# A fused attention and local transformer kernel: residual plus output bias summed in DRAM, and six output groups moved beside the first block's norm

## The chip, the cores and the metric

The kernel runs on the 8 cores of one Trainium2 chip. Each core computes one of the 8 batch rows (2048 tokens of width 1024); nothing is exchanged between cores. The metric is device time in microseconds of the slowest core, the median of several executions.

## What is computed

A first layer of dense causal attention whose scores are multiplied by a table of the distance, then a layer norm; then two local layers (window 512) with a gated feed-forward part, then a last norm (left out here: the inner parts of the two layers).

```python
x = L0_attn_x                                   # (8, 2048, 1024) float32
q, k, v = heads(x @ Wq), heads(x @ Wk), heads(x @ Wv)      # 16 heads of 64
scores = einsum('bhqd,bhkd->bhqk', q, k) * rel_emb[clip(|i - j|, 0, 16)]
attn = softmax(causal(scores) / sqrt(64))
ctx = einsum('bhqk,bhkd->bhqd', attn, v)
x1 = layernorm(x + (ctx @ Wo + bo))             # the part that the change touches
y = x1
for l in range(2):                              # window 512, 8 heads of 64
    y = y + local_attention(shift_token(y) @ wqkv[l]) @ wo[l]
    h = layernorm(shift_token(y)) * lg[l] + lb[l]
    a, g = split(h @ w1[l] + b1[l])
    y = y + (a * gelu(g)) @ w2[l] + b2[l]
out = layernorm(x1 + y)
```

## The kernel before

One list, TIMELINE, is made from numbers: `put(at, kind, n, i, j)` files a step under a due time, the list is sorted, and each of the five engine programs walks through it and issues its part of every step. So the due times set only the order on each engine; an engine waits for semaphores alone. A step's due time is no time: an engine with nothing to wait for runs ahead.

**Stage 1, dense attention.** 288 groups of scores (step U, L635; 36 for each of 8 pairs of heads), each followed by an exponential on ScalarE (L1194), for groups on the diagonal a causal mask on GpSimd (L1415, L1419), and the product with the values (step X, L654). The projections for the next pair (steps DQ, DK, L593; DV, L589) are woven between them. x for all projections is loaded at the start by GpSimd's software queue in four blocks of 2 MB, cast to bfloat16 on the way (L1383), with the first pair's weights. The weights of each later pair (wqk, L1372, two pairs ahead of use in the ring, issued when the pair before begins) go through the same queue, and so do the 82 casts of the local layers' weights from DRAM to DRAM (step PC, L1437 and L1440), one for every three score groups. GpSimd issues these DMAs between its masks, in order.

**Stage 2, output projection and first norm.** 16 chunks of 128 tokens (ch). For each: two halves of ctx @ Wo (step OP, L721), added by VectorE to the residual (L1043); statistics (L1S, L1051 and L1054), root on ScalarE (L1R, L1253), shift (L1N, L1059), norm (L1A, L1261), store to x1spill (L1O, L1626, on SyncE). Chunks 0 to 5 stand in stage 1; their residual is loaded by SyncE behind score group 149 (LDA half 0: L1565 for chunks 0 to 3, L1567 for 4 and 5), which waits until half of the dense groups are through. Chunks 6 to 11 are loaded when stage 1 ends (L1571, L1573), 12 to 15 later, in the first local block (LDS, L1618), into room that other tables leave. The bias bo is added by GpSimd with DMAs that accumulate into the residual in SBUF (step AB, L1432): six behind score group 174, the first of which waits for L1565 and L1567; ten in the first local block. VectorE's additions wait for these.

**Stage 3, local blocks.** Eight blocks of 512 tokens (four for each layer). Block 0 of the first layer runs in the same stretch as stage 2: transposes (TH, L741), values (V, L757), queries and keys (QK, L768) with rotations and norms, scores and context (S, L796; AV, L814; CN on VectorE, L1100 to L1111), output (WO, L829, L1119), then the shifted rows are copied within SBUF by SyncE (XS, L1682 to L1691), statistics (ST, L1125), root (RS), norm (AP, L1135 and L1137), transposes of the normed rows (TN, L741, copied out at L1332). From block 1 on, each block's attention is woven into the feed-forward part of the block before (F, L858 and L879). Block 1's values use weights from SyncE's queue (LDW, L1647), behind the transposed loads TD (L1672), behind the load of b2 (LDB, L1635), which waits for the store of chunk 15, since b2 takes that chunk's room. CB (L1504) is a cast copy of the stored chunks for the next blocks. B2 is the addition of b2 on GpSimd (L1540).

Of the kernel before, what the change touches and what calls it, by code (L numbers as in the profile page):

```python
# [14 lines left out]
S = 2048  # L15
# [127 lines left out]
class Sig:  # L143
# [115 lines left out]
ROW_GAP = 3.0  # L259
FIRST_LOCAL = D0 + 7 * NU + 21.3  # L260
# [17 lines left out]
def timeline():  # L278
# [64 lines left out]
    for ch in range(12):  # L343
        put(D0 + 4 * NU + 30 + 8 * ch if ch < 6 else start + 28.3 + 0.6 * (ch - 6), "AB", 0, ch)
    for j in range(4):
        put(start + 25, "LDS", 0, 12 + j)
        put(start + 34.3 + 0.6 * j, "AB", 0, 12 + j)
    for ch in range(16):
        for dh in range(2):
            g = 2 * ch + dh  # L350
            if ch < 4:
                at = D0 + 7 * NU + 9.5 + 1.0 * g
            elif ch < 6:
                at = D0 + 7 * NU + 22 + 2 * (g - 8)
            else:
                at = start + 33 + g - 12
            put(at, "OP", 0, ch, dh)
        put(at + 0.2, "L1S", 0, ch)
        put(at + 1.5, "L1R", 0, ch)
        put(at + 2.3, "L1N", 0, ch)  # L360
        put(at + 3.0, "L1A", 0, ch)
        put(at + 4.2, "L1O", 0, ch)
    put(start - 3, "ONES", 0)
    put(start + 57.2, "LDB", 0)
    put(3 * PHASE + 2, "LDB", 4)
    for n in range(8):
# [12 lines left out]
        else:  # L379
            put(FIRST_LOCAL + (0, 48, 56.5)[n] if n < 3 else 6 if n == 3 else base - 2 * PHASE + 24, "CB", n)  # L380
            for i in range(4):
                put(FIRST_LOCAL + 58 + 0.1 * i if n == 1 else base - 48 + 5 * i, "TD", n, i)
# [15 lines left out]
        for i in range(4):  # L398
# [5 lines left out]
            put(base + 57.9 + 0.1 * i, "B2", n, i)  # L404
# [6 lines left out]
    for n in range(8):  # L411
        base = PHASE * n
        for s, u in enumerate(FSLOTS):
            put(base + s - 9 if n or s >= 10 else FIRST_LOCAL + 53.4 + 0.1 * s, "LDF", n, s)
# [616 lines left out]
def vector_out(k, e, v, t):  # L1031
    i = 2 * t.i + t.j
    e.wait_ge(*(k.s.made.at(BANK_NO[t]) if i < EARLY_OUT else k.s.op.at(i)))
    if t.j == 0:
        if t.i < 12:
            e.wait_ge(*(k.s.ld_bo0.at(5) if t.i < 6 else k.s.ld_bo1.at(11)))
        else:
            e.wait_ge(*(k.s.ld_bs0, k.s.ld_bs1, k.s.ld_bs2, k.s.ld_bs3)[t.i - 12].at(t.i))
# [383 lines left out]
def gpsimd_bias_rows(k, e, v, ch):  # L1422
    if ch < 12:
        if ch in (0, 6):
            e.wait_ge(*x_ready(k, 0).at("a") if ch == 0 else x_ready(k, 2).at("b"))
        if ch in (0, 6):
            e.wait_ge(*x_ready(k, 1).at("a" if ch == 0 else "b"))
# [367 lines left out]
```

## Time and profile before

| | |
|---|---|
| median of 3 runs | 2079.31 us (2078.56 to 2081.32) |
| the profiled execution | 2085.1 us, span 2083.6 us (core 3, the slowest; the others from 2072.0) |
| mean granted TensorE clock, core 3 | 0.963 |
| busy: TensorE / VectorE / ScalarE / GpSimd | 1852.9 / 895.7 / 996.6 / 584.8 us |
| DMA: software queue q0, hardware queue q1 | 79.31 MB, 239.56 MB |

All times below are of core 3 and count from the span's start. q0 is GpSimd's software queue, q1 is SyncE's. The row of each engine on the page gives its busy share in tenths in 40 equal slices of 52.1 us. Sizes of DMA packets count the bytes written; a cast from float32 reads twice as many.

### The profile page before, as it was taken

The page shows a single profiled execution, that of the slowest core. Times are in us where ns is not written, and L with a number is a line of the kernel's source. Part 1 is how long each engine was busy: PE and PEld are TensorE (multiplying, and loading weights), DVE is VectorE, ACT ScalarE, POOL GpSimd, SP SyncE. Part 2 cuts the span into 40 slices and gives each one's busy share as a digit, 9 for nine tenths or more (in the row PEclk, how much of TensorE's full clock was granted, in tenths as well). Part 3 has the DMA queues.
Part 4 walks back from the last instruction along what each step waited for, and adds up shares of the span by engine and source line. Part 5 has one row for each costly group of instructions (what it writes and reads, how often), then busy time and mean ns, then how long its engine had stood idle before and what let it go on. Part 6 is the DMA issues. An engine that isn't in the chain of part 4 may idle for free.

```text
span 2083.6 us, 29950 instructions; the slowest of 8 cores (2072.0 to 2083.6 us)
## 1 busy us (share of the span) xinstructions
PE 1852.9 (89%) x9112; PEld 777.1 (37%) x9112; DVE 895.7 (43%) x1488; ACT 996.6 (48%) x1191; POOL 584.8 (28%) x617
## 2 busy tenths in 40 slices
PE   6899998487977589999999999999999999999996
PEld 2333332122322233443443344344344344434442
DVE  2444433243455534515435343552544533545322
ACT  0477777388653237327525623723633561472310
POOL 4334333343133033124214312221312422331100
PEclk9999999798897899999999999999999999999998
DMA  9389999999647874454765766677568456634752
GB/s 132 61 112 104 110 127 133 130 135 124 121 132 182 198 186 117 140 194 138 174 195 155 171 190 181 151 210 225 144 173 235 139 157 195 204 97 129 207 153 98
DMA packets 148348, 320.79 MB, mean 154 GB/s; under 512 B 45442, under 2 KB 50306, under 8 KB 145252
## 3 DMA queue, kind: packets, MB, share of 16 engines
q1 hardware_dynamic: 134724, 239.56, 39.0%
q0 software_dynamic: 13472, 79.31, 28.7%
q8 instruction: 82, 1.34, 0.3%
q14 instruction: 70, 0.57, 0.1%
HBM read 340.43 MB, written 74.98 MB: 199 GB/s over the span
## 4 chain that ended last, share of the span: by engine, by line
PE 69%; ACT 10%; issue 7%; DVE 6%; DMA 3%; another core or an unknown queue 2%; SPq 1%; POOL 1%; ACTq 0%; DVEq 0%; POOLq 0%
PE PS L858 21%; PE PS L879 15%; PE PS L654 6%; PE PS L768 5%; PE PS L593 4%; PE PS L635 3%; PE PS L814 3%; PE PS L829 2%; PE PS L757 2%; PE PS L589 2%; ACT M L1194 2%; PE PS L796 2%; ACT M L1203 2%; PE PS L741 1%
## 5 line engine op out<-in xcount | busy, mean ns | idle before, releaser
L858 PE MATMUL PS<-M 128*128 128x512 bf16 (+1 forms) x2752 | 653.0, 382 | 4.0 <-ACT M L1344 2.2
L858 PEld LDWEIGHTS PS<-M 128*128 128x128 bf16 (+1 forms) x2752 | 260.5, 99 | 316.7 <-issue 40.0
L1194 ACT ACTIVATE M<-PS,DS 128x1024 bf16<-128x1024 f32 (+1 forms) x288 | 297.3, 1064 | 134.7 <-DVE PS L956 74.6
L879 PE MATMUL PS<-M 128*128 128x512 bf16 (+1 forms) x1408 | 331.9, 380 | 0.0
L1146 DVE SCALAR_TENSOR_TENSOR M<-PS,COL,M 128x512 bf16<-128x512 f32 (+1 forms) x176 | 130.5, 748 | 269.6 <-PE PS L858 145.8
L1529 POOL TENSOR_TENSOR M<-M,MSK 128x256 bf16<-128x256 bf16 (+1 forms) x152 | 141.1, 928 | 327.4 <-ACT M L1312 327.4
L1312 ACT ACTIVATE M<-PS,LMX 128x1024 bf16<-128x1024 f32 (+3 forms) x152 | 158.8, 1045 | 141.1 <-PE PS L796 135.4
L879 PEld LDWEIGHTS PS<-M 128*128 128x128 bf16 (+1 forms) x1408 | 137.2, 98 | 168.9 <-issue 28.2
L654 PE MATMUL PS<-M 128*128 128x512 bf16 (+3 forms) x640 | 169.0, 368 | 32.8 <-POOL M L1415 30.3
L593 PE MATMUL PS<-M 128*128 128x512 bf16 x512 | 144.8, 393 | 24.9 <-DMA M<-xB 19.3
L1513 POOL TENSOR_TENSOR M<-M 128x512 bf16<-128x512 bf16 x64 | 70.6, 1103 | 326.4 <-DVE M L1066 260.2
L635 PE MATMUL PS<-M 64*128 64x512 bf16 (+7 forms) x880 | 113.8, 310 | 45.5 <-ACT M L1194 44.5
L1344 ACT ACTIVATE M<-PS,COL 128x512 f32<-128x512 f32 (+1 forms) x176 | 114.0, 684 | 83.3 <-PE PS L858 82.1
L1540 POOL TENSOR_TENSOR M<-M 128x1024 f32<-128x1024 f32 x32 | 74.2, 2348 | 273.0 <-DVE M L1137 240.4
L768 PE MATMUL PS<-M 128*128 128x512 bf16 x512 | 122.5, 382 | 16.4 <-DVE M L1077 14.7
L1162 DVE TENSOR_TENSOR M<-M,PS 128x512 f32<-128x512 f32 x64 | 41.8, 689 | 187.1 <-PE PS L879 187.1
L956 DVE TENSOR_TENSOR PS<-PS,GNT 128x288 f32<-128x288 f32 (+1 forms) x96 | 53.0, 553 | 125.7 <-PE PS L635 125.2
L1066 DVE CAST M<-PS 128x512 bf16<-128x512 f32 x64 | 44.3, 692 | 144.7 <-PE PS L768 144.7
L635 PEld LDWEIGHTS PS<-M 64*128 64x128 bf16 x880 | 34.0, 94 | 164.0 <-issue 163.8
L1332 ACT ACTIVATE M<-PS,COL 128x512 bf16<-128x512 f32 x64 | 49.6, 778 | 90.3 <-PE PS L741 90.1
L654 PEld LDWEIGHTS PS<-M 128*128 128x128 bf16 x640 | 51.3, 100 | 106.2 <-issue 72.4
L796 PE MATMUL PS<-M 64*128 64x512 bf16 (+1 forms) x448 | 57.8, 305 | 37.1 <-ACT M L1312 37.1
(114 smaller groups left out, 2099.5 us busy)
## 6 DMA issues: line engine op xcount, KB each, us to landing
M<-wfB SPq DMA_DIRECT2D x520, 256.0 KB, 3.3
wfB<-wfH POOLq DMA_DIRECT2D x64, 512.0 KB, 27.1
M<-wlB SPq DMA_DIRECT2D x64, 512.0 KB, 5.4
wlB<-wlH POOLq DMA_DIRECT2D x16, 512.0 KB, 17.5
M<-boH POOLq DMA_DIRECT2D x16, 512.0 KB, 15.3
M<-TrigH SPq DMA_DIRECT2D x8, 1024.0 KB, 7.3
x1spill<-M SPq DMA_DIRECT2D x16, 512.0 KB, 4.2
xmid<-M SPq DMA_DIRECT2D x16, 512.0 KB, 5.6
```

The lines of the kernel that those rows point to most:

```text
L593: mm = e.matmul(k.gbank(g), w, v.XB[:, c, 512 * t.i:512 * t.i + 512], start=c == 0, stop=c == 7)
L635: mm = e.matmul(s[:, 512 * h + lo:512 * h + hi], v.K[p % 2][rows, 128 * piece.c:128 * piece.c + 128], q[rows, at:at + hi - lo], start=True ...
L654: mm = e.matmul(k.bank(2, h)[:, piece.q:piece.q + piece.hi - piece.lo], v.V[p // 4][:, piece.c, p % 4, 64 * h:64 * h + 128], v.A[:, n % 7, ...
L768: mm = e.matmul(k.gbank(g), w[:, c, side, :], v.HT[:, c, :], start=c == 0, stop=c == 7)
L796: mm = e.matmul(k.bank(2, h)[:, part.lo:part.hi], v.KR[rows, t.i, key:key + 128], v.Q[rows, t.i, part.lo:part.hi], start=True, stop=True)
L858: mm = e.matmul(out, w[:, c, 0:rows], v.HN[n % 2][:, c, :], start=c == 0, stop=c == 7)
L879: mm = e.matmul(k.bank(i // 2, i % 2), v.MC[0:rows, kk, 128 * i:128 * i + 128], w[0:rows, kk % 2, :], start=kk == 0, stop=kk == 21)
L1146: e.scalar_tensor_tensor(v.MC[0:rows, kk, :], k.bank(in_bank(u) // 2, in_bank(u) % 2)[0:rows, :], k.COL[0:rows, n // 4, kk:kk + 1], v.G[kk ...
L1194: e.activation(v.A[:, n % 7, :, lo:512], s[:, :, lo:512], AF.Exp, bias=v.bias[p % 2][:, u.qt:u.qt + 1]).then_inc(*k.s.prob.tick(n))
L1312: e.activation(a[:, :, lo:hi], k.ps[2][:, :].rearrange("p (h t) -> p h t", h=2)[:, :, lo:hi], AF.Exp, bias=k.LMX[:, 4 + l:5 + l], scale=8. ...
L1344: e.activation(v.G[kk % 2][lo:hi, :], k.bank(in_bank(u) // 2, in_bank(u) % 2)[lo:hi, :], AF.Gelu, bias=k.COL[lo:hi, n // 4, 22 + kk:23 + k ...
L1529: e.tensor_tensor(a, a, mask, op=ALU.mult).then_inc(*k.s.smask.tick(q))
```

## The change

- A new tensor xbo in DRAM holds the residual. Four new steps XC on SyncE copy x into it, 512 rows (2 MB) each; they wait for nothing. Their due times (12, 20, 28 and 36 groups behind the first score group) put them behind SyncE's table loads, and no step of SyncE stands between.
- All 16 bias adds (AB) go into xbo, in DRAM, in rows of 4 KB, at score groups 70, 75, ... 145. Every fourth waits for its XC.
- All loads of the residual (LDA, LDS) read xbo instead of x. LDA half 0 waits for the 16 adds as well. LDS 15 is issued when stage 1 ends, ahead of one weight load; 12 to 14 as before.
- VectorE's additions wait for the load of the residual alone.
- The due times of stage 2: chunks 6 to 12 stand 1.25 apart, earlier; chunks 13, 14 and 15 (six OP groups) stand behind WO, beside the statistics and the norm of block 0; their own statistics stand behind that norm, their root, norm and store behind the transposes TN. With them move LDB (now behind TD), CB 1, 2 and 3, the first feed-forward weights, and the addition of b2 of block 0.

```diff
+    for b in range(4):
+        put(D0 + 12 + 8 * b, "XC", 0, b)
+    for ch in range(16):
+        put(D0 + 70 + 5 * ch, "AB", 0, ch)
...
+            elif ch < 13:
+                at = start + 30 + 1.25 * (g - 12)
             else:
-                at = start + 33 + g - 12
+                at = start + 52 + 0.9 * (g - 26)
...
+        else:
+            for kind, step in (("L1S", -6.8), ("L1R", 0.2), ("L1N", 0.3), ("L1A", 0.4), ("L1O", 0.5)):
+                put(start + LAST_NORM + step + 0.2 * (ch - 13), kind, 0, ch)
...
-    put(start + 57.2, "LDB", 0)
+    put(start + LAST_NORM + 2, "LDB", 0)
...
+def gpsimd_bias_rows(k, e, ch):
+    if ch % 4 == 0:
+        e.wait_ge(*(k.s.ld_xp0, k.s.ld_xp1, k.s.ld_xp2, k.s.ld_xp3)[ch // 4].at())
+    e.dma_start(out=k.xbo[128 * ch:128 * ch + 128, :], in_=k.boH, accum_op=ALU.add,
+                max_dma_last_dim=4096).then_inc(*k.s.ld_xc.tick(ch))
...
+def sync_residual_copy(k, e, b):
+    e.dma_start(out=k.xbo[512 * b:512 * b + 512, :], in_=k.xN[512 * b:512 * b + 512, :]
+                ).then_inc(*(k.s.ld_xp0, k.s.ld_xp1, k.s.ld_xp2, k.s.ld_xp3)[b].tick())
...
 def sync_residual(k, e, half):
     if half == 0:
+        e.wait_ge(*k.s.ld_xc.at(15))
         e.wait_ge(*k.s.ctxd.at(4 * NU - 1))
-        e.dma_start(out=k.X[0], in_=k.xN[0:512].rearrange("(i p) f -> p i f", p=128)
+        e.dma_start(out=k.X[0], in_=k.xbo[0:512].rearrange("(i p) f -> p i f", p=128)
```

The order on the engines, at three places. SyncE, from its table loads on, before:

```order
L1558 DMA ROW<-rowH 128x128
L1559 DMA EYE<-EyeH 128x128
L1565 DMA M<-xN 128x4x1024
L1567 DMA M<-xN 128x2x1024
L1595 DMA M<-TrigH 128x2048
```

and with the change:

```order
L1559 DMA ROW<-rowH 128x128
L1560 DMA EYE<-EyeH 128x128
L1564 DMA xbo<-xN 32x16384 x4
L1572 DMA M<-xbo 128x4x1024
L1574 DMA M<-xbo 128x2x1024
L1604 DMA M<-TrigH 128x2048
```

The four copies stand directly behind the tables, ahead of the first wait; they go as 32 pieces of 16384 elements each. GpSimd, around the weights of the sixth pair (counted from 0), before:

```order
L1440 DMA wfB<-wfH 16x8192
L1419 TENSOR_TENSOR M<-M,MSK 128x2x256
L1437 DMA wlB<-wlH 16x16384
L1415 TENSOR_TENSOR M<-M,MSK 128x2x128
L1437 DMA wlB<-wlH 16x16384 x3
L1415 TENSOR_TENSOR M<-M,MSK 128x2x128
L1372 DMA M<-wqk 128x2048
```

and with the change (L1379 is the load of wqk, L1432 the add):

```order
L1441 DMA wfB<-wfH 16x8192
L1432 DMA xbo<-boH 128x1024
L1426 TENSOR_TENSOR M<-M,MSK 128x2x256
L1438 DMA wlB<-wlH 16x16384
L1432 DMA xbo<-boH 128x1024
L1422 TENSOR_TENSOR M<-M,MSK 128x2x128
L1438 DMA wlB<-wlH 16x16384 x2
L1432 DMA xbo<-boH 128x1024
L1438 DMA wlB<-wlH 16x16384
L1422 TENSOR_TENSOR M<-M,MSK 128x2x128
L1379 DMA M<-wqk 128x2048
```

Fifteen of the sixteen adds stand ahead of this load. VectorE from the output of block 0 (L1119) to its statistics, before:

```order
L1119 TENSOR_TENSOR M<-M,PS 128x512 x2
L1043 TENSOR_TENSOR M<-M,PS 128x512
L1119 TENSOR_TENSOR M<-M,PS 128x512 x2
L1043 TENSOR_TENSOR M<-M,PS 128x512
L1051 BN_STATS ST<-M 128x6 x2
L1054 BN_AGGR MV<-ST 128x2
L1059 SCALAR_TENSOR_TENSOR NM<-MV,RS 128x1
L1119 TENSOR_TENSOR M<-M,PS 128x512 x2
L1043 TENSOR_TENSOR M<-M,PS 128x512
L1119 TENSOR_TENSOR M<-M,PS 128x512 x2
L1043 TENSOR_TENSOR M<-M,PS 128x512
L1051 BN_STATS ST<-M 128x6 x2
```

and with the change (L1126 is the output of block 0, L1050 the addition of stage 2, L1132 the block's statistics):

```order
L1126 TENSOR_TENSOR M<-M,PS 128x512
L1066 SCALAR_TENSOR_TENSOR NM<-MV,RS 128x1
L1126 TENSOR_TENSOR M<-M,PS 128x512 x7
L1050 TENSOR_TENSOR M<-M,PS 128x512 x3
L1132 BN_STATS STL<-M 128x6
L1133 BN_STATS STL<-M 128x6
L1135 BN_AGGR MVL<-STL 128x2
```

The statistics of chunks 13 to 15 left this stretch; they stand behind the block's norm.

## Rows read from the trace of the kernel before

**Rows 1.** The page, busy tenths in 40 slices: TensorE and the DMA engines.
```profile
PE   6899998487977589999999999999999999999996
DMA  9389999999647874454765766677568456634752
```
**Rows 2.** Timelines of TensorE and GpSimd: start, length, idle before and its end.
```profile
399.20 1.01 PE L654 MATMUL PS<-M 128*128 128x512 bf16 x2 [27.99 <-POOL M L1415]
...
396.43 0.90 POOL L1432 DMA_DIRECT2D M<-boH  x1 [38.72 <-DMA M<-xN]
```
**Rows 3.** Timeline of SyncE, the last table load.
```profile
7.59 0.74 SPq L1559 DMA_DIRECT2D EYE<-EyeH  x1
```
**Rows 4.** Line L1383, the x load; TensorE's timeline, first and last of four blocks.
```profile
L1383 POOL DMA_DIRECT2D M<-xB x4: 873/882/913, 2.3 to 5.5; - x4
DMA to landing us min/median/max: 16.8/30.9/40.7
...
19.25 6.45 PE L593 MATMUL PS<-M 128*128 128x512 bf16 x16 [19.25 <-DMA M<-xB]
53.30 3.62 PE L593 MATMUL PS<-M 128*128 128x512 bf16 x16
```
**Rows 5.** DMA view, packets, MB, share of each queue: 10:16, then 360:390.
```profile
q0 software_dynamic: 742, 0.77, 88.5%
q1 hardware_dynamic: 723, 0.24, 25.2%
...
q0 software_dynamic: 185, 3.05, 89.1%
q1 hardware_dynamic: 181, 0.68, 11.7%
```
**Rows 6.** Windows (busy, clock, DMA share, GB/s); L1437 from 89 to 120; 2 KB copies.
```profile
208.00:260.00 52.00, 47.58 (x261) 16.45 (x258) 22.10 (x41) 40.27 (x46) 20.06 (x28) 1.00 1.00 110
640.00:655.00 15.00, 7.85 (x37) 3.01 (x35) 3.88 (x6) 1.59 (x2) 4.80 (x6) 0.82 1.06 210
...
DMA to landing us min/median/max: 5.4/5.6/6.1
...
M<-M SPq DMA_DIRECT2D x36, 2.0 KB, 1.9
```
**Rows 7.** One wqk load, the last cast; TensorE at pairs 6 and 7 and V0.
```profile
L1372 POOL DMA_DIRECT2D M<-wqk x1: 580/580/580, 309.9 to 309.9; - x1
DMA to landing us min/median/max: 31.1/31.1/31.1
...
L1440 POOL DMA_DIRECT2D wfB<-wfH x1: 542/542/542, 511.3 to 511.3; - x1
DMA to landing us min/median/max: 37.8/37.8/37.8
...
363.57 0.60 PE L593 MATMUL PS<-M 128*128 128x512 bf16 x2
450.03 0.60 PE L593 MATMUL PS<-M 128*128 128x512 bf16 x2
575.81 1.89 PE L757 MATMUL PS<-M 128*128 128x512 bf16 x8 [0.28 <-issue]
```
**Rows 8.** Timelines at the end of block 0, and a piece of the chain.
```profile
653.03 1.28 DVE L1043 TENSOR_TENSOR M<-M,PS 128x512 f32<-128x512 f32 x2 [10.88 <-DMA M<-boH]
699.31 1.29 DVE L1051 BATCH_NORM_STATS2 ST<-M 128x6 f32<-128x512 f32 x2
701.06 1.24 ACT L1261 ACTIVATE M<-M,NM,RS 128x1024 f32<-128x1024 f32 x1 [5.22 <-DVE NM L1059]
712.55 1.94 PE L741 MATMUL PS<-EYE,M 128*128 128x128 f32 x8 [14.14 <-DVE M L1137]
711.75 8.62 DMA x1spill<-M
736.76 3.57 PE L757 MATMUL PS<-M 128*128 128x512 bf16 x8 [10.10 <-DMA M<-wlB]
```

More of the change, by code:

```diff
@@ L259 @@
 ROW_GAP = 3.0
+LATE_STAGE = 25
+LAST_NORM = 65
 FIRST_LOCAL = D0 + 7 * NU + 21.3
@@ L342, in timeline @@
     start = FIRST_LOCAL
[L343 to L347, printed above, removed]
+    for b in range(4):
+        put(D0 + 12 + 8 * b, "XC", 0, b)
+    for ch in range(16):
+        put(D0 + 70 + 5 * ch, "AB", 0, ch)
+    for j in range(3):
+        put(start + LATE_STAGE, "LDS", 0, 12 + j)
+    put(ended + 0.3, "LDS", 0, 15)
     for ch in range(16):
@@ L379, in timeline @@
         else:
-            put(FIRST_LOCAL + (0, 48, 56.5)[n] if n < 3 else 6 if n == 3 else base - 2 * PHASE + 24, "CB", n)
+            put(FIRST_LOCAL + (0, 44, 58)[n] if n < 3 else 14 if n == 3 else base - 2 * PHASE + 24, "CB", n)
             for i in range(4):
-                put(FIRST_LOCAL + 58 + 0.1 * i if n == 1 else base - 48 + 5 * i, "TD", n, i)
+                put(FIRST_LOCAL + 64 + 0.1 * i if n == 1 else base - 48 + 5 * i, "TD", n, i)
             base -= 6.5
@@ L403, in timeline @@
             put(base + 56.3 + 0.4 * i, "AP", n, i)
-            put(base + 57.9 + 0.1 * i, "B2", n, i)
+            put(base + 57.9 + 0.1 * i if n else 4.5 + 0.1 * i, "B2", n, i)
         put(base + 52.3, "LR", n)
@@ L413, in timeline @@
         for s, u in enumerate(FSLOTS):
-            put(base + s - 9 if n or s >= 10 else FIRST_LOCAL + 53.4 + 0.1 * s, "LDF", n, s)
+            put(base + s - 9 if n or s >= 10 else FIRST_LOCAL + 57 + 0.1 * s, "LDF", n, s)
             put(base + s, "F", n, s, 0)
@@ L1034, in vector_out @@
     if t.j == 0:
[L1035 to L1038, printed above, removed]
+        if t.i in (0, 4, 6, 8):
+            e.wait_ge(*x_ready(k, t.i // 4).at("b" if t.i >= 6 else "a"))
+        elif t.i >= 12:
+            e.wait_ge(*(k.s.ld_s0, k.s.ld_s1, k.s.ld_s2, k.s.ld_s3)[t.i - 12].at(t.i))
     xc = x_chunk(k, v, t.i)[:, 512 * t.j:512 * t.j + 512]
@@ L1419, in gpsimd_tri @@
         e.tensor_tensor(pair, pair, mask, op=ALU.mult).then_inc(*k.s.tri.tick(n))
[L1422 to L1427, printed above, removed]
-        done = k.s.ld_bo0 if ch < 6 else k.s.ld_bo1
-    else:
-        e.wait_ge(*(k.s.ld_s0, k.s.ld_s1, k.s.ld_s2, k.s.ld_s3)[ch - 12].at(ch))
-        done = (k.s.ld_bs0, k.s.ld_bs1, k.s.ld_bs2, k.s.ld_bs3)[ch - 12]
-    e.dma_start(out=x_chunk(k, v, ch), in_=k.boH, accum_op=ALU.add).then_inc(*done.tick(ch))
+def gpsimd_bias_rows(k, e, ch):
[3 more added lines that the diff above has]
+                max_dma_last_dim=4096).then_inc(*k.s.ld_xc.tick(ch))
 def gpsimd_precast(k, e, l, j):
@@ L1570, in sync_residual @@
         e.wait_ge(*k.s.ctxd.at(NG - 1))
[L1571 removed]
+        e.dma_start(out=k.X[1][:, 2:4, :], in_=k.xbo[768:1024].rearrange("(i p) f -> p i f", p=128)
                     ).then_inc(*x_ready(k, 1).tick("b"))
[L1573 removed]
+        e.dma_start(out=k.X[2], in_=k.xbo[1024:1536].rearrange("(i p) f -> p i f", p=128)
                     ).then_inc(*x_ready(k, 2).tick("b"))
@@ L1580, in sync_program @@
     for t in TIMELINE:
-        if t.kind == "LDA":
+        if t.kind == "XC":
+            sync_residual_copy(k, e, t.i)
+        elif t.kind == "LDA":
             sync_residual(k, e, t.i)
@@ L1617, in sync_stage @@
         e.wait_ge(*k.s.prob.at(NG - 1))
-    e.dma_start(out=v.S3[ch - 12], in_=k.xN[128 * ch:128 * ch + 128, :]
+    e.dma_start(out=v.S3[ch - 12], in_=k.xbo[128 * ch:128 * ch + 128, :]
                 ).then_inc(*(k.s.ld_s0, k.s.ld_s1, k.s.ld_s2, k.s.ld_s3)[ch - 12].tick(ch))
```

15 lines of the change are left out of this document (6 added, 9 removed), and 4 rows, old and new, of the table DMA_SIGNALS.

## The prediction

> **What bounds the kernel now.** I read the 40 slices of the page first. TensorE is busy nine tenths or more of every slice behind the fifteenth, so what is saved or lost ahead of them reaches the end one for one; the holes are in the first slice, the eighth (364 to 416 us) and slices 12 to 14, and the DMA row is full from the fourth slice to the tenth [rows 1]. Then the list of waits, for what made these holes, and the timelines for the places. GpSimd sat 38.7 us waiting for a residual load, and through it TensorE lost 28.0 us at once waiting for a causal mask [rows 2]; at the start TensorE waited 19.3 us for the first block of x [rows 4]; before the transposes of the first local block it waited 14.1 us for VectorE [rows 8].
>
> **Part 1, the wait that goes: -28.** The first bias add (L1432) waits on GpSimd for the residual, and the masks of the dense attention stand behind it: nothing runs on GpSimd between 357.7 and 396.4, and TensorE stops from 371.2 to 399.2 [rows 2]. After the change the adds wait only for copies issued in the first microseconds, so this stall goes whole. The load into SBUF waits for the adds on SyncE instead; behind it stand only the first trig load and what follows, for the end of the dense stage, so that wait costs nothing while the adds land before then.
>
> **Part 2, four copies at the program's start: +45.** The four XC steps (2 MB each, DRAM to DRAM) have no wait in front, and SyncE has nothing else to do: they go out right behind its last table load at 7.6 us [rows 3], whatever their place in the timeline says. At that moment the GpSimd queue is fetching x and the first weights. The four blocks of x land 16.8 to 40.7 us after issues at 2.3 to 5.5, that is at 19.1 to 46.2, and TensorE starts the first of its four blocks at 19.25 and the last at 53.3: the first start has no slack at all, the last has 7.1 [rows 4]. How do two queues share the DMA engines? From 10 to 16 us they moved 742 and 723 packets, although these differ in size: one packet each in turn. Between 360 and 390, with 32 KB packets in the software queue and 4 KB ones in the other, the counts are again 185 and 181, and the bytes 3.05 against 0.68 MB [rows 5]. (Half of the software queue's packets are its 4-byte signals.) A contiguous DRAM copy goes in packets of 16384 elements, here 64 KB, while the x load goes in packets of 1 KB. By turns of one packet x all but stops until the copies are through. Their duration: a cast of 1 MB read and 0.5 MB written takes 4.8 us in the full queue (0.524 MB written at 110 GB/s) [rows 6]. A copy of 2 MB is two of these by bytes read (9.8), 2.7 by bytes moved (13): four take 39 to 52 us. An uncrowded cast landed 5.6 us after its issue, some 2 of it latency by a transfer of 2 KB, which bounds four copies (eight casts by bytes read) below by 29 us [rows 6]. I take 45; the other blocks then land as far behind as the first and cost nothing more.
>
> The Trainium skill says ("DMA: Bandwidth & Descriptors", Queues, rings and completion order) that an engine goes round its queues packet by packet, a packet having 9 to 17 descriptors. The turns agree with [rows 5], the 9 to 17 do not show there. By that rule x would come in during the copies, which is rival D. The skill also states ("HBM Reference", Specifications) some 358 GB/s for each core; 1.57 MB in 4.8 us is 327. By 358 the 16.8 MB of the copies would take 47 us, an estimate.
>
> **Part 3, sixteen adds in the full queue: +48 of waits against the 28 saved.** Six adds stood in the dense stage and ten behind it; now all sixteen stand there, between score groups 70 and 145, in the same software queue as the casts and the next pair's weights. The queue is full: a wqk load of that stage lands 31.1 us after its issue at 309.9, at 341.0, and TensorE wants it at 363.6 [rows 7]. Fifteen adds now stand ahead of it. An add into SBUF takes 2.5 us (512 KB at 210 GB/s) [rows 6]; an add into DRAM reads 0.5 + 0.5 MB and writes 0.5 MB, the bytes of a cast, so at most about 4.9. I take 4, nearer to the row with the same traffic. Then the load lands at 341 + 60 = 401, TensorE waits 37.5. The next one (wanted 57 us later: 450.0 less 28.0 less 363.6 [rows 2, 7]) has one add, twelve casts and itself behind that: 401 + 4 + 59 + 5 = 469 against 458.5, another 10. Together 48, less the 28 of part 1: **+20** for the dense stage. With 2.4 per add: 13.5 + 9 - 28 = -5.5; with 4.9: 51 + 11.6 - 28 = +35. The whole queue checks it: its last cast landed at 549.1; sixteen adds at 4 for six at 2.5 put that at 598, and the first value product, whose weights share the engines with that queue, moves from 575.8 to 595.8 [rows 7]: about even, so I add no further wait. The issue of ten more adds on GpSimd (0.9 us each) is hidden under the 32 of 52 us in which it is idle [rows 6].
>
> **Part 4, the first local block: -8.** VectorE stood idle 10.9 us up to 653.03 for the adds [rows 8]; with the bias already in x its output additions start at once: -10.9. Three chunks' statistics go behind the block's norm: 3 x (1.3 and two short steps, together 1.7) [rows 8] = -5. Against it: the copies of the shifted rows were hidden under output additions of the last chunks; now three additions (2 us) cover them, and a copy takes about 5 from issue to landing: +3. So the transposes come at 699.5 for 712.55. Behind them the last three chunks are normed and stored (three chains on ScalarE, each 1.24 us of norm [rows 8] and about 1 of root and hops to VectorE, which cannot begin before its eight transposed copies), b2 and then the next block's weights wait for that store on SyncE. Before, the store ended 720.4 and TensorE stood idle 10.1 us up to 736.76 for those weights [rows 8]. Now: 708 + 7 + a store of 3 to 8.6 + 1.4 of issues + 7.2 of load = 727 to 732. Gain 5 to 10; I take 8. TensorE waits longer there than before, and the saved 13 us shrink to that.
>
> **Sum.** 45 + 20 - 8 = +57 on a profiled execution of 2085.1 us (span 2083.6): 2142. It stands 0.3% above the median of the runs, 2079.3; so **2136**. From the ends of the terms: 29 - 5.5 - 10 = +13 to 52 + 35 - 5 = +82.
>
> **The rivals.**
> A, the other side: the copies share well (small packets, or spare bandwidth at the start) and the first block comes about 5 us late; adds cost 2.4. Then 5 - 5.5 - 8 = -8, 2071; with adds fully absorbed (under 1.5 us each, which eats just the 22.5 us of slack) 5 - 28 - 8 = -31, 2048. It decides from a start delay under 13 us. For it: the start queue carries bf16 casts, and reads alone may leave room; against it: in that stretch the two queues' shares, 88.5 and 25.2%, already fill the engines, and the packet counts are equal [rows 5]. Chance 0.12.
> B, the start is held but the adds are cheap, as into SBUF: 45 - 5.5 - 8 = +31, 2111. Chance 0.25.
> C, an add in DRAM is dearer than a cast, since each 4 KB row must be read back before it is written: at 6 us the waits are 67.5 + 13 - 28 = +53, in all +90, 2169. Chance 0.13.
> D, many small packets go for each large one, so that x comes in meanwhile. The engines' work is the same, so the last block of x still lands 39 or more late, less its slack of 7.1 (53.3 against 46.2) [rows 4]: +32 at the start, +44 in all, 2123. The Trainium skill's rule on packets, cited above, is this one; the turns of one [rows 5] speak against it. Chance 0.15.
> My forecast has the remaining 0.35.
>
> **How the numbers follow.** B, C, D and the forecast are slower by more than 0.2%, about what a measurement of this kernel can tell from no change (4 us). A is faster. B's lower end (a start delay of 29) is still +13; for terms smaller than any row gives I move 0.03 of B and 0.01 of A to "same". Faster 0.11, same 0.04, slower 0.85. The range leaves out A and the upper half of C: 2082 to 2168.
>
> **What will show it.** The first matmul: at 60 to 70 us instead of 19.3 (part 2), its wait ended by the x load. No 28 us wait for a mask, but waits of the dense projections for wqk at the sixth and seventh pair, 37 and 10 us (part 3); adds landing far behind their issue. Then no 10.9 us wait of VectorE, transposes of the first block some 13 us nearer to the scores before them, and a wait of some 15 us for the next block's weights. A first matmul before 30 us would make the forecast wrong, and so would wqk loads that land in time.

## The result, and the profile after

| | before | after |
|---|---|---|
| median of 4 runs each | 2080.26 us | 2168.25 us |
| ratio, 95% interval | | 1.0422 (1.0402 to 1.0443) |
| the profiled execution | 2085.1, span 2083.6 (core 3) | 2167.8, span 2166.3 (core 7) |

The change makes the kernel slower by 88 us; forecast were 57 (2136 us), with a range from 2082 to 2168, and the time lies just past its upper end. The direction and the three places were as written, two of the sizes were not. In a few executions, whatever the kernel, one half of the chip shows a lower clock and the time is longer (2298 us in one of the four after); the ratios are taken without them. All times of the kernel after are of core 7 of its profiled execution. The two rows of the page that answer to [rows 1]:

```profile
PE   0789887836877757999999999999999999999996
DMA  9849999999997275555565566577576655734753
```

TensorE's first slice is now empty, where it was six tenths busy; the deepest hole behind it is the ninth slice (3, then 6), and the DMA row stays at 9 from the fourth to the twelfth slice, two longer than before. From the seventeenth slice on TensorE is full: what comes late ahead of it comes late at the end. The list of waits of TensorE (total, times, longest) names what it was late for:

```profile
PE PS L600 <- DMA M<-wqk: 62.9, 3, 36.9
PE PS L600 <- DMA M<-xB: 60.3, 1, 60.3
...
PE PS L764 <- DMA M<-wlB: 15.0, 2, 12.7
...
PE PS L748 <- DVE M L1144: 13.9, 1, 13.9
...
PE PS L596 <- DMA M<-wvP: 9.8, 1, 9.8
...
PE PS L661 <- POOL M L1422: 2.9, 7, 0.6
```

The 28.0 us wait for a mask [rows 2] is gone, as forecast: L661 waits 2.9 us in all for that mask. In its place stand three waits for wqk. TensorE's timeline (start, length, idle before and its end) places them, with the fourth block of x, the first value product V0 and that of block 1, V1:

```profile
60.33 0.59 PE L600 MATMUL PS<-M 128*128 128x512 bf16 x1 [60.33 <-DMA M<-xB]
75.38 9.69 PE L596 MATMUL PS<-M 128*128 128x512 bf16 x32 [9.81 <-DMA M<-wvP]
105.69 0.59 PE L600 MATMUL PS<-M 128*128 128x512 bf16 x2
373.34 1.01 PE L600 MATMUL PS<-M 128*128 128x512 bf16 x2 [13.40 <-DMA M<-wqk]
467.57 1.01 PE L600 MATMUL PS<-M 128*128 128x512 bf16 x2 [36.94 <-DMA M<-wqk]
538.23 1.01 PE L600 MATMUL PS<-M 128*128 128x512 bf16 x2 [12.56 <-DMA M<-wqk]
665.06 0.81 PE L764 MATMUL PS<-M 128*128 128x512 bf16 x3 [2.29 <-DMA M<-wlB]
795.67 0.66 PE L748 MATMUL PS<-EYE,M 128*128 128x128 f32 x2 [13.93 <-DVE M L1144]
822.43 1.01 PE L764 MATMUL PS<-M 128*128 128x512 bf16 x2 [12.72 <-DMA M<-wlB]
```

Set against the rows of before, this is the whole account, in spans (core 7 after against core 3 before):

| place | before | after | later by | the term |
|---|---|---|---|---|
| fourth block of x [rows 4] | 53.30 | 105.69 | 52.4 | start **+52.4** (forecast +45) |
| V0 [rows 7] | 575.81 | 665.06 | 89.3 | dense **+36.9** (forecast +20) |
| V1 [rows 8] | 736.76 | 822.43 | 85.7 | first local block **-3.6** |
| end of the span | 2083.6 | 2166.3 | 82.7 | the rest **-3.0** (both: forecast -8) |

The 82.7 of the spans and the 88 of the medians differ because the profiled execution of before stood 5 us above its median, and that of after did not.

**The start.** The copies' line and the queues between 18 and 60 us (packets, MB, share of 16 engines):

```profile
L1564 SPq DMA_DIRECT2D xbo<-xN x4: 589/613/732, 6.9 to 9.0; - x4
...
DMA to landing us min/median/max: 24.1/42.0/61.4
...
q1 hardware_dynamic: 147, 6.49, 88.8%
q0 software_dynamic: 148, 0.32, 8.4%
```

147 packets of one queue and 148 of the other. In the first 99 are of 64 KB, in the second 132 are of 1 or 8 KB; the rest of both are signals of 4 bytes. The queue of x moved 0.32 MB in 42 us and all but stood still. The first copy packet ran at 13.4 us, when 678 of the 1024 packets of the first block of x were through; the other 346 took until 60. The last copy, issued at 9.0, landed 61.4 us later, at 70.4.

In the queue of x the first weights for V (wvP) stand second, ahead of the other three blocks of x. They landed at 75.0, and TensorE waited 9.8 us more. The landings of the x load, and the same products in the kernel before:

```profile
L1390 POOL DMA_DIRECT2D M<-xB x4: 873/880/907, 2.3 to 5.5; - x4
...
DMA to landing us min/median/max: 57.9/80.9/90.5
...
25.59 7.07 PE L589 MATMUL PS<-M 128*128 128x512 bf16 x32
```

So the 52.4 us have three parts: the first block is 41.1 us late (60.33 for 19.25); with wvP it is 49.8 (75.38 for 25.59), and the last block lands as late as that (95.9 for 46.2); and behind its two waits TensorE needs 9.69 us for the first 32 products in place of 7.07, with a granted clock of 0.71 from 75 to 85 us where it had 1.00 before.

**The queue of the dense stage.** The sixteen adds, the three late wqk loads (issue, then landing) and the last cast:

```profile
L1432 POOL DMA_DIRECT2D xbo<-boH x16: 832/905/1210, 234.2 to 379.6; - x16
...
DMA to landing us min/median/max: 24.4/69.2/106.6
...
L1379 POOL DMA_DIRECT2D M<-wqk x1: 583/583/583, 301.2 to 301.2; - x1
...
DMA to landing us min/median/max: 71.9/71.9/71.9
...
DMA to landing us min/median/max: 104.7/104.7/104.7
...
L1441 POOL DMA_DIRECT2D wfB<-wfH x1: 519/519/519, 600.9 to 600.9; - x1
...
DMA to landing us min/median/max: 64.6/64.6/64.6
```

The wqk load issued at 362.7 landed 104.7 us later; the corresponding one of before took 31.1 [rows 7]. The queue was emptied only at 665.4 (600.9 + 64.6, 549.1 before), just as TensorE came to V0.

**The local block.** VectorE has no wait for the adds any more (10.88 us in [rows 8]). It waits at another place, for the shifted rows. VectorE's and SyncE's timelines:

```profile
783.70 0.69 DVE L1132 BATCH_NORM_STATS2 STL<-M 128x6 f32<-128x512 f32 x1 [4.77 <-DMA M<-M]
```

```profile
775.73 4.35 SPq L1700 DMA_DIRECT2D M<-M  x1
780.18 3.14 SPq L1691 DMA_DIRECT2D M<-M  x1
...
813.35 0.33 SPq L1644 DMA_DIRECT2D M<-b2H  x1
813.77 2.20 SPq L1656 DMA_DIRECT2D M<-wlB  x3
```

Two issues of the shift copies took 4.35 and 3.14 us on SyncE, and VectorE stood 4.8 us. The output products of the block (L836) also run in one piece now (10.39 us), with the six moved groups behind them, and VectorE waits for TensorE after each one, seven times 0.2 to 1.0 us. The transposes TN came at 795.67, 130.6 us behind V0 (before: 136.7). Behind them, SyncE issued the next block's weights at 813.77, after b2, after the last store; V1 waited 12.7 us for them.

### The profile page after: what moved, and what is told of

It reads as the page before. It is cut to its first block, busy times and chain, and to the rows that moved or that the text cites. A ratio compares the mean times of both kernels' runs of the same rounds, so it can differ in the third digit from the quotient of the medians.

```text
span 2166.3 us, 29943 instructions; the slowest of 8 cores (2158.2 to 2166.3 us)
## 1 busy us (share of the span) xinstructions
PE 1857.2 (86%) x9112; PEld 777.0 (36%) x9112; DVE 895.8 (41%) x1488; ACT 996.1 (46%) x1191; POOL 584.8 (27%) x617
## 4 chain that ended last, share of the span: by engine, by line
PE 69%; ACT 10%; issue 7%; another core or an unknown queue 6%; DVE 6%; DMA 1%; SPq 0%; POOL 0%; ACTq 0%; DVEq 0%; POOLq 0%
PE PS L865 21%; PE PS L886 14%; PE PS L661 6%; PE PS L775 5%; PE PS L600 4%; PE PS L642 3%; PE PS L821 3%; PE PS L764 3%; PE PS L836 2%; PE PS L596 2%; ACT M L1201 2%; PE PS L803 2%; PE PS L748 2%; ACT M L1210 2%
## 5 line engine op out<-in xcount | busy, mean ns | idle before, releaser
L600 PE MATMUL PS<-M 128*128 128x512 bf16 x512 | 146.5, 396 | 128.9 <-DMA M<-wqk 62.9
L661 PE MATMUL PS<-M 128*128 128x512 bf16 (+3 forms) x640 | 170.0, 370 | 4.7 <-POOL M L1422 2.9
L1514 POOL TENSOR_TENSOR M<-M 128x512 bf16<-128x512 bf16 x64 | 70.5, 1102 | 319.8 <-DVE M L1073 255.1
L600 PEld LDWEIGHTS PS<-M 128*128 128x128 bf16 x512 | 41.7, 100 | 186.8 <-issue 156.6
L1408 POOL TENSOR_TENSOR M<-M 128x512 bf16<-128x512 bf16 x64 | 67.3, 1057 | 120.6 <-DVE M L910 86.6
```

Of the source, the lines that this page charges most:

```text
L600: mm = e.matmul(k.gbank(g), w, v.XB[:, c, 512 * t.i:512 * t.i + 512], start=c == 0, stop=c == 7)
L661: mm = e.matmul(k.bank(2, h)[:, piece.q:piece.q + piece.hi - piece.lo], v.V[p // 4][:, piece.c, p % 4, 64 * h:64 * h + 128], v.A[:, n % 7, ...
```

## The experiments

In each, the time stands against a kernel before run on the same chip (median 2078.46, 2079.85, 2083.66, 2082.41 and 2081.90 us in the five sessions). In the diffs a line of "..." marks what is left out.

### Is it the copies at the start, and is it the turns?

**copies_after_x**: the changed kernel, copies behind the x load.

```diff
 def sync_residual_copy(k, e, b):
+    if b == 0:
+        e.wait_ge(*k.s.ld_xb3.at())
```

> The changed kernel; only SyncE now waits for the fourth block of x before it issues the four 2 MB copies. Theory of turns (the copies' 64 KB packets take every second turn of the DMA engines from the 1 KB packets of x): the first matmul is back at 19.3 us and the fourth block starts at 53.3 as before the change, the copies then run beside a queue that nobody waits for, and the whole start term of 52 us goes: 2116 us. The waits for wqk behind the fifth, sixth and seventh pair stay at some 63 us, since casts and adds keep their places. Rival, contention in general (the copies slow down whatever they run beside): the dense projections of the first block are held up a second time, first by WV and the second wqk, and at most half of the 52 us comes back: above 2140 us.

Measured: 2126.93 us (two runs, 2122.66 and 2131.21), ratio 1.0238 (1.0147 to 1.033). It lies between the two forecasts. The start term went whole, and the first block was not held up a second time, as the rival had it: first matmul at 19.5, fourth block of x at 53.3. Of the 52.4 us, some 40 came back at the end. The rest was lost again in the queue: the list of waits shows 73.6 us for wqk where there were 62.9.

```profile
PE PS L600 <- DMA M<-wqk: 73.6, 3, 35.8
```

The copies now land up to 106 us, beside a wqk load (111.2) and the first casts, and TensorE asks for its weights 52 us sooner. The backlog is there before any add: the wqk load issued at 190.6 landed 33.8 us later, the same load of the changed kernel (issued at 242.5) after 20.1. That it grew by this sharing is the likely cause; no run shows it by itself.

**copies_1k**: the changed kernel, copies at the same place, in packets of 1 KB.

```diff
-    e.dma_start(out=k.xbo[512 * b:512 * b + 512, :], in_=k.xN[512 * b:512 * b + 512, :]
-                ).then_inc(...)
+    e.dma_start(out=k.xbo[512 * b:512 * b + 512, :], in_=k.xN[512 * b:512 * b + 512, :],
+                max_dma_last_dim=1024).then_inc(...)
```

> The changed kernel; the copies go out at the same moment, but cut to packets of 1 KB, as small as those of x. Theory of turns: x now gets every second turn of 0.1 to 0.2 us, so the first block (1024 packets) is only some 10 to 15 us late, first matmul at 30 to 35 us; the last block waits longer, as all packets of x and of the copies take the engines' time, so that 25 to 35 us of the start term stay: about 2145 us. Rival, first come first served by bytes (what was issued first is moved first, however it is cut): first matmul at 60 us again and 2168 us.

Measured: 2142.61 and 2143.99 us, ratio 1.0317 (1.0273 to 1.0362). Queues from 20 to 60 us, TensorE's first matmul and its fourth block of x (core 5):

```profile
q0 software_dynamic: 2801, 3.25, 56.4%
q1 hardware_dynamic: 2808, 2.86, 41.9%
```

```profile
20.16 1.01 PE L600 MATMUL PS<-M 128*128 128x512 bf16 x2 [20.16 <-DMA M<-xB]
...
82.94 1.01 PE L600 MATMUL PS<-M 128*128 128x512 bf16 x2 [8.25 <-DMA M<-xB]
```

The counts are equal again, 2801 against 2808; only the sizes are equal now too, and the queue of x moves 3.25 MB in 40 us in place of 0.32 in 42. The fourth block is late by 29.6 us on this core, the slowest (I had said 25 to 35), and by 14 to 31 on the others. The first is late by 1 and not by 10 to 15: 753 of its 1024 packets were through when the first copy packet ran, at 13.9 us.

First come first served falls: in both kernels the x loads are issued ahead of the copies (2.3 to 5.5 us); in the changed kernel the copies held them up all the same, and with small packets the first block comes 40 us earlier. One thing is not the same as in the changed kernel. SyncE issued the first two copies at 6.5 and 7.2 us, but the issues themselves took longer, and the third and fourth went out only at 31.4 and 69.7. It does not change the reading, since the copies' queue was never empty from 20 to 60 us and moved as many packets as that of x.

The Trainium skill ("DMA: Bandwidth & Descriptors", Queues, rings and completion order) says that an engine drains a packet, typically of 9 to 17 descriptors, from one queue before it turns to the next. The 147 against 148 of the changed kernel, with 99 packets of 64 KB on one side, leave no room for 9 small ones to each large one, so for this kernel the measurement decides. (The 2801 against 2808 alone would fit any equal number a turn.)

**copies_only**: the kernel before with nothing but the four copies at the start (the diff is the XC step of the change; nobody reads xbo).

> The kernel before, with the four copies alone at the start; nobody reads what they write, and the sixteen bias adds stay where they were. My theory: the start is late by 52 us, the first matmul at 60.3, and nothing behind it changes, the 28 us stall for the masks included: 2080 + 52 = 2132 us. Rival: the slack of the casts' queue or of the residual load swallows a part (the casts start 52 us later, but so does TensorE), then the delay would be seen at the start and not at the end: below 2120 us.

Measured: 2142.06 us, ratio 1.0311 (1.0245 to 1.0377): +64 against 52 expected. The first matmul came at 60.0. Two rows (windows of 120 to 300 us, cores 1 and 5; then busy times, granted clock, DMA share, GB/s) tell what the other 12 are:

```profile
120.00:300.00 180.00, 170.05 (x836) 56.64 (x834) 76.72 (x141) 123.97 (x137) 68.34 (x91) 0.86 0.74 97
...
120.00:300.00 180.00, 164.57 (x904) 57.42 (x903) 77.65 (x144) 137.40 (x153) 73.30 (x100) 0.98 0.86 106
```

Core 1, which set the time, was granted 0.86 of the clock there, core 5 of the same execution 0.98. Core 5 ended at 2118.9 for 2072.3 before: +46.6. At its first score group it stood 50.8 later (118.6 for 67.8), and its mask stall was 6.8 us shorter (21.6 for 28.4):

```profile
PE PS L656 <- POOL M L1417: 23.9, 7, 21.6
...
PE PS L654 <- POOL M L1415: 30.7, 7, 28.4
```

So the delay of the start passes to the end almost whole: the slack of the residual load gives back a little, as the rival had it. The lower clock put the rest on cores 0 and 1. The two other cores of their die had 0.98 like core 5. TensorE had stood idle to about 60 us on all of them; why these two were then granted less stays open.

### What do the adds cost?

**no_adds**: the changed kernel without its sixteen adds, the output bias left out.

```diff
-    for ch in range(16):
-        put(D0 + 70 + 5 * ch, "AB", 0, ch)
...
-        e.wait_ge(*k.s.ld_xc.at(15))
+        for done in (k.s.ld_xp0, k.s.ld_xp1, k.s.ld_xp2, k.s.ld_xp3):
+            e.wait_ge(*done.at())
```

> The changed kernel without its sixteen adds in DRAM: the output bias is left out of the residual, all else stays. Theory (the adds' time in the software queue makes the waits for wqk): the waits of 13, 37 and 13 us go, the stall for the masks stays away, so the value product comes 28 us nearer than before the change, late by 52 - 28 = 24 us in place of 89: 2168 - 65 = 2103 us. Rival (the 52 us by which the casts start late, or the copies, keep the queue full): wqk stays late by over 20 us and the time above 2125 us.

Measured: 2099.56 us, ratio 1.0107 (1.0063 to 1.015). No wait for wqk is left on TensorE's list, none for a mask over 0.5 us. Against its own kernel before it is 22 us slower, where the changed kernel is 88: the adds cost 66 us of them. Its last cast:

```profile
L1439 POOL DMA_DIRECT2D wfB<-wfH x1: 522/522/522, 531.2 to 531.2; - x1
...
DMA to landing us min/median/max: 46.6/46.6/46.6
```

It landed at 577.8, that of the changed kernel at 665.4, with the queue never empty in between: 87.6 us for sixteen adds, **5.5 us each**, where I had taken 4 from between 2.4 and 4.9. The wqk load behind fifteen of them lands at 467.3 for 389.3, 5.2 us each.

**adds_8k**: the changed kernel, adds in rows of 8 KB.

```diff
-                max_dma_last_dim=4096).then_inc(*k.s.ld_xc.tick(ch))
+                max_dma_last_dim=8192).then_inc(*k.s.ld_xc.tick(ch))
```

> The changed kernel; each add in DRAM goes in rows of 8 KB (2048 numbers) in place of 4 KB, so half as many packets for the same bytes. Now a packet of an add takes 0.68 us, and 128 of them on 16 engines make 5.4 us. Theory (an add costs what its bytes cost, like a cast): the packets take about twice as long, an add stays at 5 us or more, waits for wqk of 55 to 63 us, 2160 to 2168 us. Rival (the time of a packet is mostly reading back before writing, a fixed part): 8 KB packets of 0.8 to 0.9 us, adds of 3.4 us, waits for wqk near 25 us, about 2130 us.

Measured: 2164.35 us, a single run, which gives no interval; what follows is read from the trace. The waits for wqk are 57.5 us for 62.9. The software queue between 400 and 440 us, here and in the changed kernel:

```profile
q0 software_dynamic: 453, 4.61, 105.9%
...
q0 software_dynamic: 606, 4.22, 99.9%
```

215 of the first are packets of 8 KB and took 1.22 us each in the mean; 389 of the second are of 4 KB and took 0.68. Twice the bytes, 1.8 times the time: an add pays mostly for its bytes, and half as many packets save a tenth. A straight line through the two sizes leaves 0.13 us a packet whatever its size, or 1.1 us an add of 128 packets (an estimate). So most of the rival's fixed part is refuted, and not all of it: an add of 5.4 to 5.5 us stands 0.6 or 0.7 above a cast with the same bytes (4.8), and this part could make that difference.

### What is the local order worth?

**old_order**: the changed kernel with the local order of the kernel before (the output groups, their norms and the steps moved with them taken back, the load for chunk 15 too; XC, AB and what the loads read stay).

> The changed kernel with the local order of the kernel before (all output groups, norms, loads and half copies where they were); the residual still comes summed from DRAM. It parts the local gain of 6 us in two. Theory (VectorE's wait of 10.9 us for the adds was on the path, and the moved groups gave little, since the copies of the shifted rows lost their cover): V1 comes some 150 us behind V0 in place of 157, 2160 us. Rival (the gain is that of the moved groups): V1 at 161 us behind V0, 2172 us.

Measured: 2170.15 us, ratio 1.041 (1.0386 to 1.0435); the changed kernel had 1.0422 (1.0402 to 1.0443). No difference in the total. In the traces, over the eight cores (slowest core in brackets):

| behind V0 | before | changed | old_order |
|---|---|---|---|
| TN | 136 to 139 (136.7) | 126 to 131 (130.6) | 127 to 129 (128.6) |
| V1 | 156 to 164 (160.9) | 151 to 157 (157.4) | 146 to 152 (152.0) |

The gain at the transposes is there without the moved groups: it is the bias that VectorE need not wait for. And V1 comes some 4 us nearer in the old order, so the moved groups cost that much behind the transposes. The totals are equal because V0 itself stood some 4 us later in this run (666 to 673 us for 664 to 669), with waits for wqk of 64 to 68 us for 62 to 65; why is not shown, as the steps that the edit moves are all issued behind V0.

**local_only**: the kernel before with the new local order alone; adds 6 to 11 six slots earlier.

```diff
-        put(D0 + 4 * NU + 30 + 8 * ch if ch < 6 else start + 28.3 + 0.6 * (ch - 6), "AB", 0, ch)
+        put(D0 + 4 * NU + 30 + 8 * ch if ch < 6 else start + 22 + 0.6 * (ch - 6), "AB", 0, ch)
...
+            elif ch < 13:
+                at = start + 30 + 1.25 * (g - 12)
             else:
-                at = start + 33 + g - 12
+                at = start + 52 + 0.9 * (g - 26)
...
```

> The kernel before with only the new order of the first local block: chunks 13 to 15 behind the block's norm, half copies, loads and turned loads moved as in the changed kernel; bias adds 6 to 11 stand some 6 slots earlier so that VectorE does not wait for them. No copies in DRAM. In the changed kernel V1 came 3 to 4 us nearer to V0 than before, and the rest of the span was 2 to 3 us shorter. Theory: the local order gives just that by itself, 2078 - 6 = 2072 us. Rival (most of the 10.9 us on VectorE was saved by the bias being in x already, and the order gives nothing, or costs): 2078 us or more.

Measured: 2085 to 2087 us in the runs behind the ratio, 1.0038 (1.0023 to 1.0053), 8 us slower, so the rival. VectorE's and TensorE's timelines:

```profile
646.54 1.29 DVE L1046 TENSOR_TENSOR M<-M,PS 128x512 f32<-128x512 f32 x2 [13.24 <-DMA M<-boH]
```

```profile
651.20 0.40 PE L799 MATMUL PS<-M 64*128 64x256 bf16 x2 [8.09 <-ACT M L1315]
```

The groups stand earlier than the bias lands. VectorE waits 13.2 us, ScalarE's roots wait for VectorE, and the exponentials behind the roots hold up scores for 8.1 us. The new order needs the bias earlier than the old one; without it, it costs.

### Is there a cheaper way to the same ends?

**late_adds**: the kernel before, first six adds later.

```diff
-        put(D0 + 4 * NU + 30 + 8 * ch if ch < 6 else start + 28.3 + 0.6 * (ch - 6), "AB", 0, ch)
+        put(D0 + 4 * NU + 58 + 5 * ch if ch < 6 else start + 28.3 + 0.6 * (ch - 6), "AB", 0, ch)
```

> The kernel before with one change: its first six bias adds stand 28 to 13 score groups later in GpSimd's program (from 58, every 5 groups, in place of from 30, every 8), when the residual load has landed. Theory (the 28 us stall is only the masks behind the waiting add, and the end of the dense stage has room in the queue for six adds of 2.5 us): the stall goes whole and nothing is late in its place, 2078 - 28 = 2050 us, at most 5 us more if the first local weights now come late behind the casts. Rival (the stall hid other lateness: casts or wqk loads that the pause let catch up): wqk waits of 10 us and more appear, above 2060 us.

Measured: 2058.67 us, ratio 0.9898 (0.9876 to 0.992), -21 us. V0 comes at 547.15 for 575.81: 28.7 us earlier, and the span of 2054.5 is 29.1 shorter; against medians it is less, as the profiled execution of before stood high. No wqk wait came in its place. The second part of the residual load landed only at 405.5, so GpSimd still waited 7.5 us and TensorE 3.3.

**late_and_local**: both edits.

> Both edits of the two kernels ahead of it, on the kernel before: later first six adds and the new local order, bias still added to the residual in SBUF. If the two gains are separate, they add: 2078 - 28 - 6 = 2044 us. If the value products are held by late weights (by 5 us) the local order does not win this back: 2050 us.

Measured: 2061.89 us, ratio 0.9912 (0.9896 to 0.9928): nothing more than late_adds. The two gains did not add, since the second is none (local_only).

**early_weights**: late_adds, with SyncE's loads for block 1 taken out from behind b2.

```diff
-        put(early + (22 if n else 0), "LDW", n, 0)
+        put(FIRST_LOCAL + 53.3 if n == 1 else early + (22 if n else 0), "LDW", n, 0)
...
-                put(FIRST_LOCAL + 58 + 0.1 * i if n == 1 else base - 48 + 5 * i, "TD", n, i)
+                put(FIRST_LOCAL + 54.35 + 0.01 * i if n == 1 else base - 48 + 5 * i, "TD", n, i)
```

> The kernel with late adds (the kernel before, first six bias adds later), and on SyncE three things earlier: the next block's first three weight loads ahead of the first feed-forward loads, and its four turned loads behind those, so that none of them stands behind the wait of b2 for the last store. Theory (the 10 to 12 us wait for the next block's weights is only SyncE's order, not transfer time): V1 comes right behind the first two feed-forward groups, 10 us earlier, 2058 - 10 = 2048 us. Rival (V1 then waits for the turned rows or for the feed-forward loads that now stand behind seven more issues): a gain of 0 to 4 us, 2055 us or more.

Measured: 2052.85 us, ratio 0.9851 (0.9834 to 0.9867), ten less than late_adds set against their own kernels before (-31 and -21). No wait for wlB is left at V1. It waits up to 6.0 us for the turned rows instead, so both readings had a part:

```profile
PE PS L654 <- POOL M L1419: 6.7, 1, 6.7
...
PE PS L757 <- DMA M<-xb: 6.0, 1, 6.0
```

The mask wait of 6.7 us stands behind the residual load that GpSimd waits for, and V0 comes some 4 us later than in late_adds (547 to 552 us over the cores, for 544 to 548).

**early_weights_local**: the new local order on top, adds 6 to 11 at start + 19.5.

> As early_weights, with the changed kernel's order of the first local block on top, and bias adds 6 to 11 issued as soon as the residual has landed (at some 615 us of the old scale), so that ScalarE's roots and VectorE's additions do not wait for them as they did in local_only. Theory (the order lets the transposes come 6 us earlier once the bias is there in time, and what stood behind the weights' wait now shows): 6 us under early_weights, 2042 us. Rival (the adds still land too late for output groups that begin at the third score tile, or GpSimd's wait holds up masks): equal to early_weights or slower.

Measured: 2050.02 us, ratio 0.9835 (0.9818 to 0.9851), not distinct from early_weights. Over the cores V1 came 12 to 15 us behind TN (14 to 19 in early_weights, 19 to 24 in late_adds), but TN 132 to 138 behind V0 (137 to 138), and on the slowest core 138, with exponentials that waited again (6.1 us).

**best**: the kernel before with shifts of place, and a narrower wait for the first four adds.

```diff
-        put(D0 + 4 * NU + 30 + 8 * ch if ch < 6 else start + 28.3 + 0.6 * (ch - 6), "AB", 0, ch)
+        put(D0 + 4 * NU + 56 + 4 * ch if ch < 6 else start + 22 + 0.6 * (ch - 6), "AB", 0, ch)
...
+        put(FIRST_LOCAL + 53.1 if n == 1 else early + (22 if n else 0), "LDW", n, 0)
...
+                put(FIRST_LOCAL + 53.2 + 0.01 * i if n == 1 else base - 48 + 5 * i, "TD", n, i)
...
-        if ch in (0, 6):
-            e.wait_ge(*x_ready(k, 1).at("a" if ch == 0 else "b"))
+        if ch in (4, 6):
+            e.wait_ge(*x_ready(k, 1).at("a" if ch == 4 else "b"))
```

> The kernel before with four shifts of place and no traffic added: the first six bias adds later (from score group 56, every 4, and the first four of them waiting only for the part of the residual that they touch), adds 6 to 11 at the place of local_only (some 8 us earlier) with the output groups left in their old order, the next block's first weights and turned loads on SyncE ahead of the first feed-forward loads. Theory (old_order: with the bias there in time the transposes come 8 us nearer to the first value product, whatever the order of the groups; early_weights_local: with weights and turned rows there, V1 comes 14 us behind the transposes in place of 24): 2058 - 8 - 10 = 2040 us, against a kernel before at 2079 to 2083. Rival (a feed-forward load that now stands behind seven issues, 12 us of them turned loads, holds up the first feed-forward group): 2047 us or more.

Measured: 2039.48 us, ratio 0.9792 (0.9778 to 0.9806). The total is as said, its parts are not: on core 1, the slowest, V1 is 14 us behind TN, but TN still 136.5 behind V0 (134 to 137 over the cores). VectorE waited 6.86 us for the last of six adds before it touched chunk 6:

```profile
619.23 1.28 DVE L1043 TENSOR_TENSOR M<-M,PS 128x512 f32<-128x512 f32 x2 [6.86 <-DMA M<-boH]
...
695.46 1.89 PE L757 MATMUL PS<-M 128*128 128x512 bf16 x8
```

**best_pairs**: the same, one semaphore for each pair of chunks.

```diff
+def bias_pair(k, ch):
+    return (k.s.ld_bo1, k.s.ld_bo2, k.s.ld_bo3)[ch // 2 - 3]
...
-            e.wait_ge(*(k.s.ld_bo0.at(5) if t.i < 6 else k.s.ld_bo1.at(11)))
+            e.wait_ge(*(k.s.ld_bo0.at(5) if t.i < 6 else bias_pair(k, t.i).at(t.i | 1)))
...
```

> The kernel of the run named best, in which VectorE still waited 6.9 us for the last of adds 6 to 11, although the add for the chunk that it works on had landed 13 us earlier. Now each pair of chunks has a semaphore of its own, and VectorE waits only for its pair. Theory (in the changed kernel 8 us of the first block are gained by the bias being there when VectorE comes to chunk 6, and by nothing else): no wait of over 1 us, the transposes 129 to 131 us behind V0 in place of 136.5, 2039 - 6 = 2033 us. Rival (what made the transposes earlier in old_order was something else of the changed kernel, and VectorE's additions wait for TensorE anyway): transposes at 136 us, 2039 us.

Measured: 2032 to 2036 us in the runs behind the ratio, 0.9761 (0.9744 to 0.9778), 50 us under the kernel before. Its VectorE and TensorE (core 0):

```profile
607.54 0.69 DVE L1047 TENSOR_TENSOR M<-M,PS 128x512 f32<-128x512 f32 x1
```

```profile
673.21 1.94 PE L745 MATMUL PS<-EYE,M 128*128 128x128 f32 x8 [17.26 <-DVE M L1141]
...
685.35 5.15 PE L862 MATMUL PS<-M 128*128 128x512 bf16 x15 [4.52 <-DMA M<-wfB]
690.34 1.89 PE L761 MATMUL PS<-M 128*128 128x512 bf16 x8
```

No wait for the bias; TN 130 to 133 us behind V0 on all eight cores. The transposes gain some 5 us over best, in the old order of the groups and without a copy in DRAM; from the kernel before it is 7, where old_order had 9. On core 0 a feed-forward load, behind the turned loads on SyncE, now costs 4.5 us: the rival of the run before, come true once TN was early enough.

## Why the prediction was right and wrong

**Part 1, the mask stall: as forecast.** It went whole, and late_adds shows the same 28 to 29 us at V0 with nothing else changed.

**Part 2, the copies: the mechanism right, the size off by 7.** The copies' packets held x back, and copies_after_x put the first matmul back at 19.5. Two steps missed. The first is the duration: I took 45 us out of 39 to 52, and the packets of the copies ran from 13.4 to 69.5 us, 56 us. The second is "the other blocks then land as far behind as the first and cost nothing more". The first block was 41 us late, less than the 45, because two thirds of it were through before the copies and the rest had its turns; what stood behind it in the queue, wvP and the other blocks, was 50 us late, and TensorE waited 9.8 us for wvP. The last 2.6 us are the lower clock behind the waits, which no term of mine had. So the 45 was nearer to the 52.4 than its working: a copy time too short, and a first block taken for all of them.

**Part 3, the adds: the mechanism right, the size off by 17, the largest miss.** "I take 4, nearer to the row with the same traffic" is the step that failed. An add took 5.5 us in the queue (no_adds), above even the 4.9 that I gave as the most. Rival C's price (6) was nearer to it; its reason, a fixed cost of reading back each row, holds at most for the 0.6 or 0.7 us above a cast, since adds_8k shows that most of the price goes by bytes. Also, I asked only of the loads for pairs 6 and 7. The one for pair 5 had eight adds ahead of it; it came to land 71.9 us after its issue where 29.8 were usual, 42 more for 28 of slack, and TensorE waited 13.4. At 4 us each that wait would have been 4 us, so the omission was small and the price large. The other two waits were 36.9 and 12.6 for 37.5 and 10: with the first wait already paid, a dearer queue gave about the same numbers there, and that they match is luck. "So I add no further wait" at V0 was off by 2.3.

**Part 4, the local block: -6.6 in all for -8, but for a reason in part other than mine.** VectorE's 10.9 us did vanish, and that alone carries the gain (old_order, best_pairs). The 5 us from the moved statistics did not come: in old_order the transposes are as early without them, and V1 some 4 us earlier. In their place stand VectorE's waits for TensorE and 4.8 us for the shifted rows, for which I had allowed 3. So the transposes were 6 us nearer to V0 and not 13. The wait for the next block's weights was 12.7 us for the "some 15". Of the last 3.0 us, gained behind V1, no run tells the cause; between the cores of one execution this stretch varies by 2 to 4.

**The sum.** 7 + 17 + 1.5 = 26 us of miss, on 57. The scaling to the median took away 6 more: I set the sum against a profiled execution that stood high, and the one after did not stand high in turn. Rivals A, B and D fall: A by the first matmul at 60.3, A and B by the price of an add, D by 147 packets against 148. (B's time should read 2110 by its own sum, not 2111.)

## What to carry to other kernels

Here a DRAM-to-DRAM copy in 64 KB packets, started beside a load in 1 KB packets, left that load one small packet for each large one; give such a copy a wait, however early it seems harmless. Before adding DMAs to a full queue, walk through every later load in it with the slack of each, and price an operation by all bytes that it moves, from a row with the same traffic; here even that was 0.6 to 0.7 us an add too low. And look first whether a wait can be removed by place: four shifts of due times and finer semaphores gave 50 us here, where the copy that was to save the wait cost 88.

## What the runs showed of the hardware

- Two queues moved equal numbers of packets with unequal sizes (147 to 148, signals counted, with 99 of 64 KB on one side and none over 8 KB on the other) and with equal ones (2808 to 2801, nearly all of 1 KB).
- Four copies of 2 MB within DRAM, beside a starved load, had packets running for 56 us; the last landed 61 us after its issue. Cut to 1 KB packets they landed by 121 us on one core, since SyncE's issues themselves were held back (the third and fourth went out at 31.4 and 69.7 us).
- An add of 512 KB that accumulates in DRAM cost 5.5 us in the full queue; one into SBUF 2.5 [rows 6].
- In copies_only two cores of one die were granted 0.86 of the clock from 120 to 300 us, where the other six had 0.98, all of them after an idle stretch to about 60 us. The levels are 1.2 and 2.4 GHz; a mean of 0.86 is a part of the time at the lower one.
